# Four layers of a graph network: 22 gathered rows a node in place of 23, and a third neighbour per half selected by rank

## The chip, the cores and the metric

The kernel runs on one core of one Trainium2 chip. The metric is the device time of one execution in microseconds, as the median of several runs. The names of the engines are TensorE (PE), VectorE (DVE), ScalarE (ACT), GpSimd (POOL) and SyncE (SP).

## The reference

There are 8 graphs of 1024 nodes with 128 features, and an integer adjacency matrix for each. Four layers are applied one after the other, each on the normalized and rectified features, and each is added to x:

```
h = maximum(layernorm(x), 0);  x = x + L0(adj, h)
h = maximum(layernorm(x), 0);  x = x + L1(h, adj)
h = maximum(layernorm(x), 0);  x = x + L2(h, adj)
h = maximum(layernorm(x), 0);  x = x + L3(h, adj)
```

The change lies in L0, which takes for each node the elementwise maximum over its first 25 neighbours:

```
pri = -arange(N)
vals, idx = top_k(where(A != 0, pri, -inf), 25)
feats = where(valid, X[idx], -inf)
agg = feats.max(axis=2)                     # and 0 joins where degree <= 25
out = relu(concatenate([X, agg]) @ W + b)
```

L1, L2 and L3 are attention layers: softmax over the neighbours of leaky_relu(s1[i] + s2[j]), times the transformed features. L2 has four heads, the others one.

## The kernel before, in words

**Order of the work.** Everything is written by hand, engine by engine, with semaphores. `turn(b, more, more2)` is the program of one graph: the end of L0 for graph b, then attention layers 1, 2 and 3. Beside the attention of graph b, every engine does pieces of L0 of graph b+1 (if `more`) and of the masks, ranks and lists of graph b+2 (if `more2`). Where each piece stands is set by tables, keyed by (layer, step i), that `beside` looks up on each engine: `TURNS`, `RANKS`, `NEAR`, `CODES`, `LISTS`, `MAXIMA`, `ONE_HOTS` and `UNIT_MAXIMA`. Step -1 is ahead of a layer. In this document turn 0 is the one of graph 0, and so on to turn 7; turn 7 has nothing beside it, turn 6 nothing of a next-but-one graph.

**The first 25 neighbours, in two ways.** Adjacency is cut to the first 25 neighbours of each node (`mark_near`). Neighbours are packed by four into codes, and for each node the first `FIRST` rows of a table in memory are gathered, where a row holds the maximum over a subset of four neighbouring nodes. `FIRST` rows cover at least the first `FIRST` neighbours. GpSimd issues one indirect DMA for each of the rows of a tile of 128 nodes (`gather`, line 467), into one of three buffers. VectorE takes the maximum of a tile's rows (`take_maximum`): two passes of pairs (line 587) and a reduction (line 591). GpSimd may gather tile t only when the maximum of tile t - 3 is taken (`gather_free`). `MAXIMA` puts the maximum of tile 1 at (2, 0), tile 4 at (2, 14), tile 5 at (3, 1), tile 6 at (3, 7), and tile 7 stands in the next turn, ahead of the second half of the relu (line 875).

The neighbours number `FIRST` to 24 are selected by rank instead, `NP = S - FIRST` of them for each half of the nodes. One such piece is called a unit. `pick` (line 623, VectorE) writes the one-hot matrix of a rank, `unit` (line 1295, TensorE) multiplies the features, in three bf16 parts, by it (24 products of 512 columns into one bank of PSUM), and `fold` (lines 633 and 636, VectorE) takes it up into the maximum `aggT`. The one-hot matrices lie in parts of `edges` that are free at that time. `join` (line 645) brings both ways together after `turn_agg` (line 1322, TensorE) has transposed the gathered maxima. Graph 0 has numbers of its own (`FIRST_0 = 15`), which stay.

**An attention layer.** TensorE turns the features (line 1308), multiplies by the weights (line 1416) and spreads s1 over the partitions (line 1380). ScalarE makes rough edges from that (line 1092), VectorE marks them with the mask (lines 698 and 701 in layers 1 and 3, lines 710 and 712 in layer 2), and TensorE sums tile by tile (line 1470 in layers 1 and 3, lines 1478 and 1483 in layer 2). In layer 2 the heads go in two groups of two; the steps 0 to 7 are the first group, 8 to 15 the second. Step 0 of the sums goes through all tiles of edges, so it starts when VectorE has marked the last head of the group. At the start of a turn TensorE counts ranks of the next graph (line 1268, into `ps_acc`) ahead of the transposition of the gathered maxima.

Of the kernel before, what the change touches and what calls it, by code (L numbers as in the profile page):

```python
# [15 lines left out]
S = 25  # L16
FIRST = 23
FIRST_0 = 15
# [21 lines left out]
def graph_layers(nc, x, adj, w0, b0, w1, a1, w2, b2, a2, w3, a3, out):  # L40
# [16 lines left out]
    NP = S - FIRST  # L57
# [42 lines left out]
    MAXIMA = {(1, 2): 0, (2, 0): 1, (2, 3): 2, (2, 7): 3, (2, 14): 4, (3, 1): 5, (3, 7): 6}  # L100
    ONE_HOTS = {(1, 5): 0, (2, -1): 1, (2, 10): 2, (2, 12): 3}
    UNIT_MAXIMA = {(2, -1): 0, (3, 0): 3}
    HALF_NORMS = ((1, 6), (2, 13))
# [35 lines left out]
    with ExitStack() as ctx:  # L139
# [97 lines left out]

        unit_out = [ps_s[:, 0, :], ps_acc[:, 1, :], ps_s[:, 0, :], ps_s[:, 1, :]]

# [244 lines left out]
        def _(dve):  # L484
# [182 lines left out]
            def beside(b, layer, i, more2):  # L667
# [8 lines left out]
                if (layer, i) in UNIT_MAXIMA:  # L676
                    fold(b + 1, UNIT_MAXIMA[layer, i])
                if (layer, i) in ONE_HOTS:
                    pick(b + 1, ONE_HOTS[layer, i])
                if (layer, i) in MAXIMA:  # L680
                    take_maximum(b + 1, MAXIMA[layer, i])

            def attention(b, layer, more, more2):
# [104 lines left out]
                if more and layer == 2:  # L788
                    fold(b + 1, NP - 1)
                for g in range(1, HG):  # L790
# [457 lines left out]
        def _(pe):  # L1248
# [123 lines left out]
            def attention(b, layer, more, more2):  # L1372
# [12 lines left out]
                for half in range(int(layer == 1), 2):  # L1385
# [4 lines left out]
                    if more and not half:  # L1390
                        if layer == 2:
                            make_codes(b + 1, 5)

                            pe.wait_ge(rank_kept, 2 * (b + 1) * T + 12)
                            unit(b + 1, NP - 2)
                        else:
                            make_codes(b + 1, 7)

                            pe.wait_ge(rank_kept, 2 * (b + 2) * T)
                            unit(b + 1, NP)  # L1400
# [17 lines left out]
                for g in range(min(H, 2)):  # L1418
                    if more and g:

                        pe.wait_ge(unit_used, units(b + 1, NP - 1))
                    spread_s1(g)
# [8 lines left out]
                if more and layer == 2:  # L1431

                    pe.wait_ge(wh_sb, b * 24 + 16)
                    unit(b + 1, NP - 1)
                if more and layer == 3:
                    unit(b + 1, NP + 1)
                WJ = 2 * H * D1
                HG = H // GROUPS[layer]
                for i in range(GROUPS[layer] * T):
# [13 lines left out]
                    if i >= 2:  # L1453

                        pe.wait_ge(acc_used, n - 1)
                    if more and layer == 2 and i == 1:
                        pe.wait_ge(unit_used, units(b + 1, NP))
                    acc = ps_acc[:, i % 2, 0:2 * HG * D1]
# [160 lines left out]
```

## Time and profile before

| what | us |
|---|---|
| median of 3 runs | 2219.88 |
| lowest and highest | 2218.84, 2220.26 |
| the profiled execution | 2216.77 |
| its span in the trace | 2214.7 |

In the profiled execution TensorE was granted 0.816 of its full clock on the mean. A page of the profile gives busy time by engine, the chain of work that ended last, the costliest groups of instructions and the transfers. The idle time before a group is put down to what ended it. A wait matters only where the waiting engine is itself waited for; the chain in order of time is the view that tells this.

### The profile page before, as it was taken

Reading aid. Unit: us, or ns where it says so; the run is one execution under the profiler, and the core shown is the slowest. Engines: PE = TensorE matmul, PEld = TensorE weight load, DVE = VectorE, ACT = ScalarE, POOL = GpSimd, SP = SyncE. Lnnn points to the kernel's source line nnn. Section 1 sums busy time; section 2 is a strip of 40 time slices with the busy share of each in tenths; the row PEclk is TensorE's granted clock in tenths of the full one; section 3 lists DMA queues with packets and bytes.
Section 4 is the critical chain, followed back from the end, with each engine's and each line's share of the span. In section 5 each row is a group of like instructions: output and inputs, shape, how many; then the busy total and the mean of one; then the engine's idle time right before and its main releaser. Section 6 shows DMA issues by size and latency. Waiting matters only on the chain.

```text
span 2214.7 us, 49247 instructions
## 1 busy us (share of the span) xinstructions
PE 1562.4 (71%) x20011; PEld 1218.8 (55%) x20053; DVE 1606.8 (73%) x4037; ACT 1055.7 (48%) x2129; POOL 1537.7 (69%) x1422
## 2 busy tenths in 40 slices
PE   3978568767687587776678586875687767773576
PEld 2434447555466366565476364664475654662475
DVE  4887787667877777857976778667777678765564
ACT  3232556434744446435554437434554356433553
POOL 4787777777877778777787777777777777771000
PEclk7989789777898698787897788976887788885897
DMA  6355422333223322343313432233223432220000
GB/s 206 107 195 186 96 69 41 78 89 88 52 58 89 87 70 54 68 93 83 68 45 79 92 84 52 60 90 95 60 54 77 90 77 48 56 58 12 1 3 10
DMA packets 94965, 167.15 MB, mean 75 GB/s; under 512 B 26514, under 2 KB 59924, under 8 KB 92692
## 3 DMA queue, kind: packets, MB, share of 16 engines
q0 software_dynamic: 45056, 92.36, 20.1%
q1 hardware_dynamic: 49684, 71.65, 10.0%
q8 instruction: 158, 2.59, 0.5%
q14 instruction: 67, 0.55, 0.1%
HBM read 142.94 MB, written 20.97 MB: 74 GB/s over the span
## 4 chain that ended last, share of the span: by engine, by line
PE 31%; DVE 28%; POOL 18%; issue 11%; ACT 9%; DMA 2%; SPq 1%; DVEq 0%; POOLq 0%; ACTq 0%
POOL gathered L467 18%; PE ps_acc L1470 8%; ACT edges L1092 4%; PE ps_acc L1295 3%; PE ps_s L1268 3%; PE ps_acc L1416 3%; DVE edges L698 3%; DVE edges L701 3%; PE ps_acc L1478 3%; PE ps_x L1380 2%; DVE edges L710 2%; DVE part L774 2%; DVE gathered L587 1%; PE ps_s L1295 1%; DVE edges L712 1%
## 5 line engine op out<-in xcount | busy, mean ns | idle before, releaser
L467 POOL DMA_INDIRECT gathered<-h_table,index x1408 | 1535.2, 1090 | 464.6 <-issue 426.4
L1470 PE MATMUL ps_acc<-part,edges 128*128 128x129 bf16 x6144 | 448.2, 237 | 190.9 <-DVE edges L701 190.9
L1470 PEld LDWEIGHTS ps_acc<-part,edges 128*128 128x128 bf16 x6144 | 407.8, 106 | 223.7 <-issue 151.7
L1478 PE MATMUL ps_acc<-part,edges 128*128 128x66 bf16 x6144 | 310.0, 198 | 122.5 <-DVE edges L710 115.7
L1154 ACT ACTIVATE cols<-ps_acc,t_neg 128x33 f32<-128x33 f32 (+1 forms) x384 | 127.3, 338 | 554.2 <-PE ps_acc L1470 380.5
L1478 PEld LDWEIGHTS ps_acc<-part,edges 128*128 128x128 bf16 x6144 | 273.3, 101 | 140.4 <-issue 123.5
L1483 PE MATMUL ps_acc<-npart,mask 128*128 128x66 bf16 x3072 | 274.1, 201 | 0.4 <-issue 0.4
L1092 ACT ACTIVATE edges<-ps_x,s_steep 128x1024 bf16<-128x1024 f32 x224 | 236.0, 1119 | 58.1 <-PE ps_x L1380 44.3
L1031 ACT ACTIVATE h<-xc,shift,rstd 128x128 f32<-128x128 f32 x192 | 79.0, 483 | 214.5 <-DVE shift L510 214.5
L587 DVE TENSOR_TENSOR gathered<-gathered 128x1408 f32<-128x1408 f32 (+3 forms) x128 | 158.3, 1237 | 29.1 <-DMA gathered<-h_table,index 26.9
L1483 PEld LDWEIGHTS ps_acc<-npart,mask 128*128 128x128 bf16 x3072 | 170.9, 101 | 0.5 <-issue 0.5
L710 DVE TENSOR_TENSOR edges<-edges,mask 128x1024 bf16<-128x1024 bf16 x224 | 143.8, 688 | 32.4 <-ACT edges L1092 31.1
L815 DVE TENSOR_TENSOR cols<-cols 128x258 f32<-128x258 f32 (+1 forms) x128 | 45.9, 359 | 141.6 <-ACT cols L1154 125.7
L1308 PE MATMUL ps_x<-ident,h 128*128 128x128 f32 x256 | 65.4, 326 | 105.7 <-ACT h L1031 103.1
L1092 ACT ACTIVATE edges<-ps_s,s_steep 128x1024 bf16<-128x1024 f32 x128 | 137.8, 1208 | 0.0
L1154 ACT ACTIVATE cols<-ps_acc,t_pos 128x33 f32<-128x33 f32 (+1 forms) x384 | 126.9, 337 | 0.0
L1295 PE MATMUL ps_s<-edges,h_part 128*128 128x512 bf16 x483 | 124.1, 420 | 3.1 <-issue 2.7
L1268 PE MATMUL ps_s<-near,minus_one 128*128 128x256 bf16 x700 | 110.1, 291 | 1.8 <-ACT ranks L1065 1.8
L1308 PEld LDWEIGHTS ps_x<-ident,h 128*128 128x128 f32 x256 | 34.9, 147 | 134.5 <-issue 110.0
L1048 ACT ACTIVATE near<-ps_mask 128x1024 bf16<-128x1024 bf16 x64 | 66.0, 1031 | 86.9 <-PE ps_mask L1256 83.6
L1416 PE MATMUL ps_acc<-wr,hT 128*128 128x131 f32 (+1 forms) x384 | 98.2, 401 | 10.7 <-ACT wh L1113 9.2
L1268 PE MATMUL ps_s<-near,before 128*128 128x256 bf16 x200 | 59.6, 302 | 50.8 <-issue 44.0
(162 smaller groups left out, 2704.0 us busy)
## 6 DMA issues: line engine op xcount, KB each, us to landing
adj_in<-in_adj_dram SPq DMA_DIRECT2D x64, 512.0 KB
gathered<-h_table,index POOLq DMA_INDIRECT x1408
h_table<-edges SPq DMA_DIRECT2D x16, 1024.0 KB, 6.4
edges<-in_x_dram SPq DMA_DIRECT2D x8, 512.0 KB, 5.3
x_next<-h_table SPq DMA_DIRECT2D x32, 128.0 KB
h<-h_table SPq DMA_DIRECT2D x32, 128.0 KB, 3.2
x_next<-in_x_dram SPq DMA_DIRECT2D x8, 512.0 KB
out_dram<-xc SPq DMA_DIRECT2D x16, 256.0 KB, 2.9
```

The source lines that it names most:

```text
L467: nc.gpsimd.indirect_dma_start(out=gathered[:, t % SLOTS, k * C:(k + 1) * C], out_offset=None, in_=rows, in_offset=bass.IndirectOffsetOnAx ...
L587: step(nc.vector.tensor_tensor(rows[:, 0:pairs, :], rows[:, 0:pairs, :], rows[:, left - pairs:left, :], ALU.max))
L710: ins = nc.vector.tensor_tensor(edges[:, g, t, :], edges[:, g, t, :], mask[:, t, :], ALU.min)
L1092: nc.scalar.activation(edges[:, g, t, :], s1_row(k).rearrange("p a n -> p (a n)"), ACT.Relu, bias=s2_steep[:, at:at + 1], scale=STEEP).the ...
L1154: ins = nc.scalar.activation(halves[:, i % 4, s, g * D1:(g + 1) * D1], acc[:, g, s, :], ACT.Copy, scale=e[:, at:at + 1])
L1268: ins = nc.tensor.matmul(dst[:, r % 2, j % 2 * 2 * P:(j % 2 + 1) * 2 * P].rearrange("p (t n) -> p t n", t=2), minus_one[:, 0:1].to_broadca ...
L1295: ins = nc.tensor.matmul(unit_bank(b, u), h0_part[:, k, j, :], one_hot(b, half, u)[:, j, :], start=(j == k == 0), stop=(j == T - 1 and k = ...
L1308: ins = nc.tensor.transpose(ps_x[:, half, t % 4 * P:(t % 4 + 1) * P], src[:, t, :], ident[:, :])
L1416: nc.tensor.matmul(o, hT[:, t * P:(t + 1) * P], wr[layer][:, :], start=True, stop=True)\
L1470: ins = nc.tensor.matmul(acc[:, side * D1:(side + 1) * D1], edges[:, 2 * side, j, t * P:(t + 1) * P], part[:, k, at:at + D1], start=(j == ...
L1478: nc.tensor.matmul(acc[:, g * 2 * D1:(g + 1) * 2 * D1], edges[:, g0 + g, j, t * P:(t + 1) * P], part[:, k, at:at + 2 * D1], start=(j == g ...
L1483: ins = nc.tensor.matmul(acc_v[:, :, 1, :], mask[:, j, t * P:(t + 1) * P], npart[:, k, at:at + HG * D1].rearrange("p (h d) -> p h d", h=HG ...
```

## The change

`FIRST` goes from 23 to 22, so `NP` goes from 2 to 3 and each graph after the first has six units for four. Units 0 to 2 belong to the first half of the nodes, units 3 to 5 to the second. The second pass of the maxima takes 5 pairs for 6. Unit 0 stays ahead of the second half of the features in layer 2; units 1 and 2 stand together ahead of the sums of layer 2. Unit 3 stands ahead of the second half of the features in layer 3; units 4 and 5 stand together ahead of the sums of layer 3, unit 5 behind a wait for the fold of unit 3, whose bank it takes. Unit 1 now goes to the bank of step 0 and unit 2 to that of step 1.

```diff
-FIRST = 23
+FIRST = 22
...
-    ONE_HOTS = {(1, 5): 0, (2, -1): 1, (2, 10): 2, (2, 12): 3}
-    UNIT_MAXIMA = {(2, -1): 0, (3, 0): 3}
+    ONE_HOTS = {(1, 5): (0,), (2, -1): (1, 2), (2, 10): (3,), (2, 12): (4,), (3, -1): (5,)}
+    UNIT_MAXIMA = {(2, -1): 0, (3, 0): 4, (3, 1): 5}
...
-        unit_out = [ps_s[:, 0, :], ps_acc[:, 1, :], ps_s[:, 0, :], ps_s[:, 1, :]]
+        unit_out = [ps_s[:, 0, :], ps_acc[:, 0, :], ps_acc[:, 1, :], ps_s[:, 0, :], ps_s[:, 1, :], ps_s[:, 0, :]]
...
-                if (layer, i) in ONE_HOTS:
-                    pick(b + 1, ONE_HOTS[layer, i])
+                for u in ONE_HOTS[layer, i] if (layer, i) in ONE_HOTS else []:
+                    pick(b + 1, u)
...
                 if more and layer == 2:
-                    fold(b + 1, NP - 1)
+                    fold(b + 1, 1)
+                    fold(b + 1, 2)
...
                             pe.wait_ge(rank_kept, 2 * (b + 1) * T + 12)
-                            unit(b + 1, NP - 2)
+                            unit(b + 1, 0)
...
-                        pe.wait_ge(unit_used, units(b + 1, NP - 1))
+                        pe.wait_ge(unit_used, units(b + 1, 1))
                     spread_s1(g)
...
                     pe.wait_ge(wh_sb, b * 24 + 16)
-                    unit(b + 1, NP - 1)
+                    unit(b + 1, 1)
+                    unit(b + 1, 2)
                 if more and layer == 3:
-                    unit(b + 1, NP + 1)
+                    unit(b + 1, 4)
+
+                    pe.wait_ge(unit_used, units(b + 1, 4))
+                    unit(b + 1, 5)
...
-                    if more and layer == 2 and i == 1:
-                        pe.wait_ge(unit_used, units(b + 1, NP))
+                    if more and layer == 2 and i < 2:
+                        pe.wait_ge(unit_used, units(b + 1, 2 + i))
```

The orders below are of the steady turns. Line numbers of the changed kernel are up to five higher behind the edits. TensorE ahead of the sums of layer 2, before:

```order
L1380 MATMUL ps_x<-hT,wr 128x512 x2
L1380 MATMUL ps_s<-hT,wr 128x512 x2
L1424 MATMUL ps_small<-ident,top_s 4x128
L1426 MATMUL ps_small<-top_diag,one 128x4
L1295 MATMUL ps_acc<-edges,h_part 128x512 x24
L1256 MATMUL ps_mask<-ident_bf,adj_bf 128x128 x8
L1478 MATMUL ps_acc<-part,edges 128x66 x6
```

and with the change:

```order
L1381 MATMUL ps_x<-hT,wr 128x512 x2
L1381 MATMUL ps_s<-hT,wr 128x512 x2
L1425 MATMUL ps_small<-ident,top_s 4x128
L1427 MATMUL ps_small<-top_diag,one 128x4
L1296 MATMUL ps_acc<-edges,h_part 128x512 x48
L1257 MATMUL ps_mask<-ident_bf,adj_bf 128x128 x8
L1483 MATMUL ps_acc<-part,edges 128x66 x6
```

The 24 products of unit 1 have become 48, of units 1 and 2; the transposition of a mask (`ps_mask`) and the first sum (`part,edges`) follow as before.

VectorE at the same place, where it marks the second head of the first group, before:

```order
L712 SCALAR_TENSOR_TENSOR edges<-ps_x,wh,mask 128x1024 x4
L636 TENSOR_TENSOR aggT<-aggT,ps_acc 128x512
L710 TENSOR_TENSOR edges<-edges,mask 128x1024 x8
L587 TENSOR_TENSOR gathered<-gathered 128x1408
L587 TENSOR_TENSOR gathered<-gathered 128x768
L591 TENSOR_REDUCE agg<-gathered 128x128
```

and with the change:

```order
L712 SCALAR_TENSOR_TENSOR edges<-ps_x,wh,mask 128x1024 x4
L636 TENSOR_TENSOR aggT<-aggT,ps_acc 128x512 x2
L710 TENSOR_TENSOR edges<-edges,mask 128x1024 x8
L587 TENSOR_TENSOR gathered<-gathered 128x1408
L587 TENSOR_TENSOR gathered<-gathered 128x640
L591 TENSOR_REDUCE agg<-gathered 128x128
```

A second fold (`aggT<-aggT,ps_acc`) stands between the edges of the first head and those of the second, and the second pass of the maxima has 640 columns for 768.

VectorE ahead of layer 2, before:

```order
L565 TENSOR_SCALAR index<-top,first_row 128x24
L633 COPY aggT<-ps_s 128x512
L623 TENSOR_SCALAR edges<-ranks 128x4096
L721 TENSOR_TENSOR wh<-wh,b_all 128x1120
L724 TENSOR_REDUCE top_s<-wh 128x4
L726 TENSOR_SCALAR s_steep<-wh 128x32
```

and with the change:

```order
L565 TENSOR_SCALAR index<-top,first_row 128x24
L633 COPY aggT<-ps_s 128x512
L623 TENSOR_SCALAR edges<-ranks 128x4096 x2
L721 TENSOR_TENSOR wh<-wh,b_all 128x1120
L724 TENSOR_REDUCE top_s<-wh 128x4
L726 TENSOR_SCALAR s_steep<-wh 128x32
```

Two picks (`edges<-ranks`) for one stand ahead of the bias sum (`wh<-wh,b_all`).

## Rows read from the trace of the kernel before

**Rows 1.** Page: busy time of each engine.
```profile
PE 1562.4 (71%) x20011; PEld 1218.8 (55%) x20053; DVE 1606.8 (73%) x4037; ACT 1055.7 (48%) x2129; POOL 1537.7 (69%) x1422
```

**Rows 2.** Page, costliest groups: busy, mean ns, idle; then the tile `gathered`: minimum/median/maximum.
```profile
L467 POOL DMA_INDIRECT gathered<-h_table,index x1408 | 1535.2, 1090 | 464.6 <-issue 426.4
...
L467 POOL DMA_INDIRECT gathered<-h_table,index x1408: 940/947/7202, 29.2 to 2002.8; - x176
```

**Rows 3.** Chain that ended last, three windows: start us, us, what.
```profile
337.08 1.27 POOL gathered L467
...
723.93 3.97 DMA gathered<-h_table,index
...
1872.91 1.27 POOL gathered L467
```

**Rows 4.** Waits over the span: us in total, times, longest us.
```profile
DVE gathered L587 <- DMA gathered<-h_table,index: 26.9, 7, 11.0
...
PE ps_x L1322 <- DVE agg L591: 13.6, 2, 13.0
```

**Rows 5.** Timeline, turn 6: start us, us, engine; the idle time before in brackets.
```profile
1872.91 1.27 POOL L467 DMA_INDIRECT gathered<-h_table,index  x1 [1.22 <-DVE agg L591]
...
1908.42 1.21 DVE L623 TENSOR_SCALAR edges<-ranks 128x4096 bf16<-128x4096 f16 x1
...
1908.62 1.83 POOL L467 DMA_INDIRECT gathered<-h_table,index  x1 [0.30 <-issue]
...
2006.68 2.62 DVE L587 TENSOR_TENSOR gathered<-gathered 128x1408 f32<-128x1408 f32 x2 [11.02 <-DMA gathered<-h_table,index]
...
2010.83 1.12 PE L1322 MATMUL ps_x<-ident,agg 128*128 128x128 f32 x4 [12.96 <-DVE agg L591]
```

**Rows 6.** Timeline, VectorE: relu of the second half, at the start of turns 1, 2, 3, 6.
```profile
478.32 0.69 DVE L875 SCALAR_TENSOR_TENSOR xc<-ps_s,x_next 128x512 f32<-128x512 f32 x1 [1.25 <-PE ps_s L1327]
...
734.86 0.69 DVE L875 SCALAR_TENSOR_TENSOR xc<-ps_s,x_next 128x512 f32<-128x512 f32 x1 [1.25 <-PE ps_s L1327]
...
990.32 0.69 DVE L875 SCALAR_TENSOR_TENSOR xc<-ps_s,x_next 128x512 f32<-128x512 f32 x1 [1.25 <-PE ps_s L1327]
...
1758.40 0.69 DVE L875 SCALAR_TENSOR_TENSOR xc<-ps_s,x_next 128x512 f32<-128x512 f32 x1 [1.25 <-PE ps_s L1327]
```

**Rows 7.** Turn 3, start of layer 2; two windows: busy by engine, then PEclk.
```profile
1072.40 1.33 DVE L721 TENSOR_TENSOR wh<-wh,b_all 128x1120 f32<-128x1120 f32 x1 [0.60 <-ACT wh L1113]
...
1076.74 5.13 PE L1295 MATMUL ps_acc<-edges,h_part 128*128 128x512 bf16 x23 [0.16 <-issue]
...
1094.41 0.68 DVE L636 TENSOR_TENSOR aggT<-aggT,ps_acc 128x512 f32<-128x512 f32 x1
...
1095.84 0.49 PE L1478 MATMUL ps_acc<-part,edges 128*128 128x66 bf16 x6 [13.52 <-DVE edges L710]
...
1095.00:1100.00 5.00, 4.05 (x63) 3.44 (x63) 5.00 (x10) 0.00 (x0) 4.01 (x4) 0.56 0.61 156
1100.00:1105.00 5.00, 4.90 (x87) 3.62 (x88) 4.93 (x6) 3.35 (x9) 3.17 (x4) 1.00 0.33 41
```

**Rows 8.** Groups of VectorE by form: the second pass of the maxima.
```profile
L587 DVE TENSOR_TENSOR gathered<-gathered 128x768 f32<-128x768 f32 x56 | 53.6, 958 | 1.9
```

**Rows 9.** Turn 3, start of layer 3: timelines.
```profile
1168.93 0.17 DVE L724 TENSOR_REDUCE top_s<-wh 128x1 f32<-128x8 f32 x1 [3.40 <-ACT wh L1113]
...
1179.36 0.68 DVE L633 COPY aggT<-ps_s 128x512 f32<-128x512 f32 x1
...
1182.66 0.81 PE L1470 MATMUL ps_acc<-part,edges 128*128 128x129 bf16 x6 [4.24 <-DVE edges L701]
...
1194.48 4.76 PE L1470 MATMUL ps_acc<-part,edges 128*128 128x129 bf16 x48
...
1199.52 2.93 PE L1470 MATMUL ps_acc<-part,edges 128*128 128x129 bf16 x48
...
1199.94 0.74 DVE L664 TENSOR_SCALAR mask<-ranks 128x2048 bf16<-128x2048 f16 x1 [2.35 <-ACT cols L1154]
```

## The prediction

> **What bounds the kernel now.** I read the busy shares first, then the chain that ended last in order of time, then the waits, and last the timelines of two places. No engine is full: VectorE is the busiest with 73%, TensorE has 71%, GpSimd 69% [rows 1]. GpSimd's share is nearly all row gathers. One issue takes 0.947 us (median) and 0.30 us pass before the next (426.4 us over 1408 issues) [rows 2], so GpSimd is occupied for 1.25 us an issue, 1.39 us on the mean (0.30 plus a mean issue of 1090 ns), and 184 gathers fill about 256 us of a turn. The question is whether anybody waits for them.
>
> The chain answers by stretch [rows 3]. It runs through GpSimd from 337 to 724 us, then leaves it, and comes back at 1872.91 us, where a gather waited 1.22 us for VectorE to free a buffer. In between, for four and a half turns, it runs through TensorE, VectorE and ScalarE. The waits say the same [rows 4]: VectorE stands 26.9 us for gathered rows in all, in the seven turns that gather, and 11.02 us of that is one wait, at 2006.68 [rows 5]. TensorE, which comes next, waits for the maxima's result only twice, 13.6 us in all, and 12.96 us of it is that same place; the other is 0.64 us (13.6 less 12.96), at the end of turn 1. In the other turns TensorE is then still counting ranks, so VectorE's other six waits, 15.9 us or 2.6 each, cost nothing. The cause of the exception is in the code: turn 6 has no next-but-one graph to rank, so TensorE is through early and the gathers are last.
>
> A turn here goes from one relu of the second half (line 875) to the next [rows 6]: 256.54 us for turn 1, 255.46 for turn 2, then 768.08 for turns 3 to 5, 256.03 each. Turn 2 began 0.5 us late against the others and was 0.6 us short: something takes such a shift in. TensorE's granted clock changes between 0.50 and 1.00 (1.2 and 2.4 GHz) at given places of a turn, as near 1099.4 us, since the window from 1095 to 1100 has 0.56 and the next 1.00 [rows 7]. Work that spans such a change and starts a little later has more of itself at full clock. I take that as the reason, which the rows suggest and don't prove.
>
> **The change, part by part.** *Gathers.* 56 issues go (one in each of 8 tiles of 7 graphs), 70 us of GpSimd at 1.25. In turns 0 to 5 that buys nothing but the 0.64 us above, which the turn would swallow like other small shifts: 0. In turn 6 the path starts again at the maximum of tile 1 in layer 2 (GpSimd's wait at 1872.91) and has four tiles to gather after it: 4 x 1.25 = **-5.0 us**; at the mean rate it would be -5.6. It fits into VectorE's wait of 11.02 us, so what bounds there afterwards is still the gather, with about 6 us to spare.
>
> *Maxima.* The second pass takes 5 pairs, 640 columns, for 768 (958 ns) [rows 8]; in proportion that is 0.16 us less. Two of them lie on turn 6's path: **-0.3**. Elsewhere they are beside it.
>
> *Selection on TensorE.* Two more units a turn, 24 products of 512 columns each, 5.13 us at full clock [rows 7]. In layer 2 the added one stands right behind the old one, in front of a wait of 13.52 us for VectorE's edges. It takes 5.1 of the 13.5: 0. If that cover were gone, the price would be 5.1 a turn. In layer 3 the added one waits for the fold of unit 3, done at 1180.04, and ends some 5 us later [rows 9]. TensorE now starts its sums at 1182.66 and then goes at VectorE's pace, six products (0.81 us) for each tile of edges, until shortly before 1194.48 [rows 9]. Starting 3 us later it finds finished tiles and catches up: 0. Behind the new wait on TensorE's queue are the mask turn of one tile and the first sum. ScalarE, who takes the mask, gets it 1 to 2 us later and next waits for that sum anyway.
>
> *Selection on VectorE.* The picks (1.21 us) [rows 5] are added in front of layers 2 and 3. The idle time there is 0.60 us in layer 2 and 3.40 in layer 3 [rows 7, 9]. The rest in layer 2, 0.6 us, delays only the bias sum, and the exponentials' inputs wait for TensorE's spreads behind it: 0, with 0.6 as the upper end. The fold added in layer 3 meets 2.35 us of idle time at 1199.94: 0. The fold added in layer 2 does not: it stands between two rows of edge work, VectorE has no gap there, and TensorE waits for what follows. The existing fold starts at 1094.41 and the next operation at 1095.01, so **+0.6 us** a turn.
>
> How often is it paid? In turn 6 once, since it comes before the maximum that restarts the gathers. In turns 0 to 5 between 0 and 3.6 us. I take one 0.6 us, because a shift of that size in turn 2 was taken in: **+1.2** in all.
>
> *Picks against gathers.* A gather issued with a pick running took 1.83 us for 0.947 [rows 5], 0.9 us more. Turn 6's path gets one more pick, in front of layer 3: **+0.9**. The Trainium skill, "SBUF — State Buffer", section "Who interferes with whom", says that a VectorE instruction in a two-port mode holds the pair of ports it shares with GpSimd and the later one fully blocks. By that rule the term could be the pick's whole 1.2 us, and the sum 0.3 us higher.
>
> **Sum:** -5.0 - 0.3 + 1.2 + 0.9 = -3.2 us. The profiled execution took 2216.77 us (span 2214.7), 3.1 below the median of 2219.88; it would come to 2213.6, and the median to 2216.7. A measurement can tell about 0.2% from no change, 4.4 us (2215.4 to 2224.3), so my forecast is: no change that can be told.
>
> **The rivals.** *A larger gain at the end.* If the issues saved go at the mean rate (-5.6), the pick costs nothing, the maxima save 0.3, turns 0 to 5 take in every fold and only turn 6's 0.6 is left, that is -5.3. Turn 7 begins earlier against its changes of clock; a block of 48 products took 4.76 us at half clock and 2.93 at full [rows 9], so up to 1.8 more: 2212.8. For it: the shifts taken in. Against: a shift can be taken in this way too, and then the gain shrinks.
>
> *TensorE stays fast in layer 3.* The added unit fills time in which TensorE idled, and if the granted clock is then 1.00 when the second sum begins (4.76 us for 2.93 says that most of it ran at half), each turn saves up to 1.8 us: six turns, -10.8 more, 2205.9. Against: TensorE would be paced by VectorE again from about 1188 to 1193, and after such a stretch it was at half clock before. The Trainium skill, "TensorE: Matmul & The Clock Gate", section "Part 1: The HAM clock gate", has it that "the default state is throttled, and activity releases the throttle". By that rule this case is possible; the paced rows are why it gets little.
>
> *The clock rises later in layer 2* (the other side). TensorE's first sum starts at 1095.84, and the clock goes from 0.50 to 1.00 near 1099.4 [rows 7]. The fold moves the start to 1096.4. If the chip then grants full clock only after the sum, the spread that ScalarE's next edges wait for, and the second sum, run at half. Priced by the block above, 1.8 us a turn; over six turns +10.8, so 2227.5, or about 2222 if the turns take half of it in. It decides as soon as the rise comes after the first sum has ended, near 1101 in turn 3. For it: the start now coincides with the stretch that brought the rise. Against: only 0.6 us of shift.
>
> *The gathers bound every turn*: 56 x 1.39 = 78 us less, 2142. GpSimd is nearly continuous, which speaks for it; two waits of TensorE in seven turns speak against it.
>
> **How the numbers follow.** The forecast has 0.48 (with the case that all seven folds count, -0.2, inside it), the larger gain at the end 0.24, TensorE fast in layer 3 0.08, gathers everywhere 0.02, the later clock 0.18. Faster: 0.24 + 0.08 + 0.02 = 0.34; the same 0.48; slower 0.18. The range runs from 2208, below the larger gain, to 2226, which takes in most of the later clock; it leaves out 2205.9 and 2142 and the full 2227.5, under 0.2. The forecast's own range is 2214 to 2221: fold once or seven times, the issues at 1.25 or 1.39, the pick at 0 to 1.2.
>
> **What would show it.** GpSimd about 77 us less busy or waiting; in turns 1 to 5 long waits of gathers for VectorE's maxima, about 10 us a turn, and almost no wait of VectorE for gathered rows; turns 3 to 5 still 256 us from relu to relu; in turn 6 VectorE's wait down from 11.0 to 6 or 7 us. Two units back to back in layer 2, then TensorE idle for 8 to 9 us. It is wrong if the turns change by more than half a microsecond each, if TensorE's first sum in layer 3 ends later than VectorE's last edges, or if the granted clock at the start of layer 2's sums is not 0.50 for about the same time.

## The result and the profile after

The changed kernel takes **2213.97 us** (median of 20 runs, 2211.08 to 2217.09); the kernel before took 2218.83 beside it (20 runs, 2214.49 to 2221.44). The ratio is 0.998, with a 95% interval of 0.9974 to 0.9987: 4.9 us less by the medians, a gain that the interval tells from none, and just about the 0.2% that the prediction took as the least to be told. The forecast was 2216.7, its own range 2214 to 2221.

The page of the changed kernel, busy shares and the group of the gathers (line numbers have moved by one from 790 on, by five from 1440 on):

```profile
PE 1627.9 (74%) x20347; PEld 1240.9 (56%) x20389; DVE 1626.9 (74%) x4065; ACT 1055.4 (48%) x2129; POOL 1480.1 (67%) x1366
...
L467 POOL DMA_INDIRECT gathered<-h_table,index x1352 | 1477.6, 1093 | 517.4 <-issue 407.2
```

Against [rows 1, 2]: 56 gathers fewer, GpSimd 57.6 us less busy, TensorE 65.5 us more, VectorE 20.1 more. The time GpSimd gained, it waits. The waits over the whole span say for whom:

```profile
POOL gathered L467 <- DVE agg L591: 83.3, 8, 11.9
...
DVE gathered L587 <- DMA gathered<-h_table,index: 8.2, 1, 8.2
```

GpSimd stands 83.3 us (12.2 before) for buffers that VectorE's maxima free, 11.9 us a turn in the middle turns, ahead of tile 4. VectorE's seven waits for rows [rows 4] have become one, in turn 6. So the first reading held: in turns 0 to 5 nobody waits for the gathers.

Timeline of VectorE, relu of the second half at the start of turns 1, 2, 3, 6 and 7, beside [rows 6]:

```profile
477.92 0.69 DVE L876 SCALAR_TENSOR_TENSOR xc<-ps_s,x_next 128x512 f32<-128x512 f32 x1 [1.25 <-PE ps_s L1328]
...
733.90 0.69 DVE L876 SCALAR_TENSOR_TENSOR xc<-ps_s,x_next 128x512 f32<-128x512 f32 x1 [1.25 <-PE ps_s L1328]
...
989.90 0.69 DVE L876 SCALAR_TENSOR_TENSOR xc<-ps_s,x_next 128x512 f32<-128x512 f32 x1 [1.25 <-PE ps_s L1328]
...
1757.90 0.69 DVE L876 SCALAR_TENSOR_TENSOR xc<-ps_s,x_next 128x512 f32<-128x512 f32 x1 [1.25 <-PE ps_s L1328]
...
2009.67 0.69 DVE L876 SCALAR_TENSOR_TENSOR xc<-ps_s,x_next 128x512 f32<-128x512 f32 x1 [2.17 <-PE ps_s L1328]
```

Turns 2 to 5 are 256.00 us each, turn 1 255.98. Turn 6 is 251.77 (2009.67 less 1757.90) for 256.51 before: -4.7. What follows the relu at 2009.67 takes 202.1 us for 199.8, so the profiled execution gives 2.3 back: its span is 2211.8 for 2214.7. In the eight traces below that gather 22 rows this end takes 200.9 to 203.1 us, but in the four with 23 rows it takes 201.9 to 202.7: it is the trace of the kernel before that stands apart, and not the row count.

**Inside a turn of 256.00** much has moved. Start of layer 2 in turn 3, TensorE's timeline and two windows (columns as in [rows 7]):

```profile
1076.40 10.31 PE L1296 MATMUL ps_acc<-edges,h_part 128*128 128x512 bf16 x47 [0.16 <-issue]
...
1096.31 0.49 PE L1483 MATMUL ps_acc<-part,edges 128*128 128x66 bf16 x6 [9.16 <-DVE edges L710]
...
1100.92 2.72 PE L1381 MATMUL ps_x<-hT,wr 128*128 128x512 f32 x4
```

```profile
1095.00:1100.00 5.00, 3.68 (x58) 3.29 (x59) 5.00 (x9) 0.00 (x0) 0.00 (x0) 0.50 0.30 102
1100.00:1105.00 5.00, 5.00 (x72) 3.46 (x71) 4.40 (x5) 2.14 (x6) 0.00 (x0) 0.75 0.02 3
```

Counted from the turn's relu, the first sum starts 0.9 us later than in [rows 7] (106.41 for 105.52), but the granted clock goes from 0.50 to 1.00 at 112.56 for 109.08. The window from 1100 has 0.75 for 1.00, and the spread that ScalarE waits for takes 2.72 us for 1.96. VectorE's mask edges then lie 1.6 us behind those of before. The rival "the clock rises later" did happen. It is not unit 2 that brings it: in the trace with that unit cut short, below, the clock falls at 95.6 us and not at 102.3, and still rises at 112.6. The fold is what is left: from the first fold's start to the next edges VectorE takes 1.38 us for 0.60, and with the fold later, below, the rise is early again.

Layer 3 of the same turn, TensorE (unit 5, then the second sum and the first ranks), and the stretch before the next relu:

```profile
1184.76 2.54 PE L1296 MATMUL ps_s<-edges,h_part 128*128 128x512 bf16 x11
...
1193.97 2.94 PE L1475 MATMUL ps_acc<-part,edges 128*128 128x129 bf16 x48
...
1199.96 0.27 PE L1269 MATMUL ps_s<-near,before 128*128 128x256 bf16 x1
...
1218.13 3.47 PE L1328 MATMUL ps_s<-w_sb,hT 128*128 128x128 f32 x16
1221.39 3.20 PE L1475 MATMUL ps_acc<-part,edges 128*128 128x129 bf16 x48
```

```profile
1185.00:1190.00 5.00, 4.63 (x49) 3.12 (x47) 4.90 (x8) 1.97 (x2) 3.97 (x4) 1.00 0.15 43
...
1215.00:1220.00 5.00, 5.00 (x48) 4.78 (x46) 4.62 (x14) 2.48 (x4) 3.78 (x5) 0.85 0.30 70
```

The second sum takes 2.94 us where it took 4.76 [rows 9]: TensorE is fast in layer 3, which was another rival. The ranks begin 210.06 us after the relu, 1.9 us earlier than before (211.98; 1202.30 in that trace). But this turn has a stretch at half clock, 1218.5 to 1221.9, that turn 3 of before does not have (turn 1 of before has it at the same place, 228.5 to 232.0 us after its relu): L1328's 16 products take 3.47 us for 2.05, the 48 sums behind them 3.20 for 2.93. That is 1.7 us given back, and by the relu both turns are even. Just ahead of the fall TensorE had run the bias, 16 products of a single row (L1334, 1216.15 to 1218.20); in the kernel before they stand 1.9 us later in the turn.

The end of turn 6, beside [rows 5]:

```profile
2001.57 2.48 DVE L587 TENSOR_TENSOR gathered<-gathered 128x1408 f32<-128x1408 f32 x2 [8.21 <-DMA gathered<-h_table,index]
...
2005.59 1.11 PE L1323 MATMUL ps_x<-ident,agg 128*128 128x128 f32 x4 [10.02 <-DVE agg L591]
```

VectorE's wait fell from 11.02 to 8.21 us. From the restart of the gathers behind the maximum of tile 1 to the last issue's end it is 125.5 us for 130.8 (-5.3); the restart comes 1.0 us later in the turn, and the stretch from the last issue's end to the relu takes 10.8 us for 11.2. These three are the -4.7.

### The profile page after: what moved, and what is told of

Same layout as the page of the kernel before. It is cut to its first block, busy times and chain, and to the rows that moved or that the text cites. A ratio compares the mean times of both kernels' runs of the same rounds, so it can differ in the third digit from the quotient of the medians.

```text
span 2211.8 us, 49933 instructions
## 1 busy us (share of the span) xinstructions
PE 1627.9 (74%) x20347; PEld 1240.9 (56%) x20389; DVE 1626.9 (74%) x4065; ACT 1055.4 (48%) x2129; POOL 1480.1 (67%) x1366
## 4 chain that ended last, share of the span: by engine, by line
PE 39%; DVE 34%; ACT 11%; issue 10%; POOL 4%; DMA 1%; SPq 1%; DVEq 0%; POOLq 0%; ACTq 0%
PE ps_acc L1475 9%; ACT edges L1093 4%; POOL gathered L467 4%; PE ps_acc L1483 4%; PE ps_acc L1417 4%; DVE edges L698 3%; DVE edges L701 3%; PE ps_s L1269 3%; PE ps_acc L1296 3%; PE ps_x L1381 3%; DVE part L774 3%; PE ps_s L1296 2%; PE ps_acc L1488 2%; DVE gathered L587 2%; DVE edges L712 2%
## 5 line engine op out<-in xcount | busy, mean ns | idle before, releaser
L467 POOL DMA_INDIRECT gathered<-h_table,index x1352 | 1477.6, 1093 | 517.4 <-issue 407.2
L1475 PE MATMUL ps_acc<-part,edges 128*128 128x129 bf16 x6144 | 416.4, 229 | 146.5 <-DVE edges L701 145.6
L1475 PEld LDWEIGHTS ps_acc<-part,edges 128*128 128x128 bf16 x6144 | 384.8, 102 | 170.3 <-issue 108.8
L1483 PEld LDWEIGHTS ps_acc<-part,edges 128*128 128x128 bf16 x6144 | 271.5, 101 | 107.8 <-DVE aggT L636 65.5
L1296 PE MATMUL ps_s<-edges,h_part 128*128 128x512 bf16 x651 | 173.7, 432 | 18.1 <-DVE aggT L633 14.9
L587 DVE TENSOR_TENSOR gathered<-gathered 128x1408 f32<-128x1408 f32 (+3 forms) x128 | 150.9, 1179 | 10.4 <-DMA gathered<-h_table,index 8.2
L816 DVE TENSOR_TENSOR cols<-cols 128x258 f32<-128x258 f32 (+1 forms) x128 | 45.9, 359 | 137.2 <-ACT cols L1155 109.5
L1296 PEld LDWEIGHTS ps_s<-edges,h_part 128*128 128x128 bf16 x672 | 71.0, 109 | 113.4 <-issue 39.3
## 6 DMA issues: line engine op xcount, KB each, us to landing
out_dram<-xc SPq DMA_DIRECT2D x16, 256.0 KB, 2.7
```

Source lines behind the costliest of these rows:

```text
L467: nc.gpsimd.indirect_dma_start(out=gathered[:, t % SLOTS, k * C:(k + 1) * C], out_offset=None, in_=rows, in_offset=bass.IndirectOffsetOnAx ...
L587: step(nc.vector.tensor_tensor(rows[:, 0:pairs, :], rows[:, 0:pairs, :], rows[:, left - pairs:left, :], ALU.max))
L1296: ins = nc.tensor.matmul(unit_bank(b, u), h0_part[:, k, j, :], one_hot(b, half, u)[:, j, :], start=(j == k == 0), stop=(j == T - 1 and k = ...
L1475: ins = nc.tensor.matmul(acc[:, side * D1:(side + 1) * D1], edges[:, 2 * side, j, t * P:(t + 1) * P], part[:, k, at:at + D1], start=(j == ...
L1483: nc.tensor.matmul(acc[:, g * 2 * D1:(g + 1) * 2 * D1], edges[:, g0 + g, j, t * P:(t + 1) * P], part[:, k, at:at + 2 * D1], start=(j == g ...
```

## The experiments

Each ran timed beside the kernel before; ratios are to those runs. That kernel's median was 2219.55 beside the first four, 2226.71 beside the next four, 2231.31 beside the next three and 2218.41 beside the last. The versions with 22 gathers lay between 2204 and 2215 in every group, so a ratio of the second or third group looks larger than the same time in the first. The groups ran on different chips; whether that is the reason wasn't tried. Where different groups are compared the text says so. "Turns" are those of the profiled executions, relu to relu.

### The gathers alone

```diff
-                for k in range(FIRST_0 if b == 0 else FIRST):
+                for k in range(FIRST_0 if b == 0 else FIRST - 1):
...
-                left = FIRST_0 if is_first(b) else FIRST
+                left = FIRST_0 if is_first(b) else FIRST - 1
```

> The kernel before, with 22 gathers per node and no unit more (the neighbour of rank 22 is left out of the maxima of graphs 1 to 7). Theory P (the turns are pinned: TensorE's clock changes take small shifts in, and gathers bound only the end of turn 6): turns 2 to 5 stay at 256.0 us from relu to relu, turn 6 falls from 256.5 by 5 to 6, and the whole by 3 to 6 us (ratio 0.9975 to 0.9985). Rival G (the gathers set the pace of every turn): every turn 10 to 11 us shorter, the whole 70 us or more (0.968). Rival C (the units added by the change cost 1 to 2 us a turn and hide a larger gain of the gathers): turns 2 to 5 each 1 to 2 us shorter than 256.0, the whole 10 to 15 us shorter (0.994).

Measured: 2204.0 us, ratio 0.9928 (0.9912 to 0.9943), 15.5 us less. Turn 6 is 249.64, turns 2 to 5 253.91, 255.00, 253.59, 255.00: 254.4 on the mean for 255.9 before (255.45 and three of about 256), 1.5 us less each, where the prediction gave nothing. The profiled execution took 2208.5, 4.5 us above its kernel's median, and that of before lies 2 to 3 below its own, so the medians show more than these turns. Turns 2 to 5 gain nothing from a wait of TensorE for rows, for there was none. The granted clock differs. Turn 4 begins at the same place against the clock's changes in both traces (the first fall is 3.27 and 3.28 us after the relu); up to the sums of layer 3 TensorE is some 0.1 us ahead; then the clock comes back at 204.65 us after the relu, for 208.08 before. The second sum of layer 3, without the change and with the gathers alone:

```profile
1450.49 4.76 PE L1470 MATMUL ps_acc<-part,edges 128*128 128x129 bf16 x48
```

```profile
1449.86 3.21 PE L1470 MATMUL ps_acc<-part,edges 128*128 128x129 bf16 x48
```

From there TensorE is 1.6 us ahead, and after the next rise, at 249.0 us for 252.5, it is 2.4 ahead, which is the turn's gain (253.59 for 256.00). So an edit that took away no wait of TensorE bought 6 us over turns 2 to 5, by way of the clock. What gave the first 0.1 us isn't settled: the edit takes rows from GpSimd, and it also shortens VectorE's second pass of the maxima (825 ns for 958, eight in a turn), and the two were not tried apart.

### One and six operations of VectorE in layer 2, in the kernel before

```diff
                     fold(b + 1, NP - 1)
+                    dve.wait_ge(unit_used, units(b + 1, NP))
+                    for _ in range(1):
+                        step(nc.vector.tensor_tensor(aggT[:, 0:512], aggT[:, 0:512], aggT[:, 0:512], ALU.max))
+                        step.settle()
```

The second kernel has range(6).

> The kernel before, with one more VectorE maximum of 128x512 (about 0.6 us, writes what was there) behind the fold ahead of the sums of layer 2, where the change puts its second fold. Theory P: turns 2 to 5 at 256.0 us as before, the whole longer by 0 to 1.5 us. Rival A (costs on the chain add up): turns 2 to 5 at 256.6, the whole 4.2 us longer. Rival C (in the changed kernel a later rise of the clock in layer 2 was cancelled by a faster layer 3, which is missing here): turns 2 to 5 at 257 to 258.5, the whole 8 to 16 us longer.

> The kernel before, with six such VectorE maxima in place of one, about 3.7 us, at the same place. Rival A: every turn 3.7 us longer, the whole 25 us. Theory P: a delay of this size can't be taken in wholly; turns come out longer by a fixed amount near 3.4 us, all equal from turn 2 on, the whole 20 to 25 us longer; or, if more is taken in, 256.0 again.

Measured: one, 2226.92 us, 1.0036 (1.0021 to 1.0051); six, 2253.27 us, 1.0143 (1.0127 to 1.0159). Turns 2 to 5 are 257.7 on the mean with one, 261.3 with six. The one operation takes 0.73 us up to the next, the six 4.36 (not the 3.7 expected), so +1.8 us for 0.73 and +5.5 for 4.36. Both profiled executions lie above their kernels' medians, by 5.2 and 2.7 us. By the medians the cost is 7.4 and 33.7 us over seven turns, 1.1 and 4.8 a turn. With one, full clock in layer 2 comes at 112.3 to 113.2 us after the relu for 109.08, as in the changed kernel. So a small delay there is not taken in; it costs 1.5 to 2.5 times itself, by the mechanism of the third rival. The large one costs little more than itself.

### The selection alone

The changed kernel, 23 rows gathered again (the 23rd is then both gathered and selected).

```diff
-FIRST = 22
+FIRST = 23
...
-    NP = S - FIRST
+    NP = S - FIRST + 1
```

> The changed kernel with 23 rows gathered per node again, all three neighbours per half still selected by rank: the other half of the change, against the kernel before. The 23rd row is gathered and selected both, so nothing is left out. The gathers alone were worth -15.5 us (ratio 0.9928, some -1.5 us in each of turns 2 to 5 and -5 in turn 6), the whole change -4.9. Theory A (the two halves add; the change's small result is the gain of the gathers, eaten by the selection): this kernel is slower than before by 15.5 - 4.9 = 10.6 us, ratio near 1.005, turns 257 to 258 us, full clock in layer 2 near 112.5 us after the relu for 109. Theory B (turns are held at 256.0 us and the halves don't add): turns 1 to 5 stay at 256.0, turn 6 comes to 256.5 + 0.6 + 0.9 = 258.0 at most, ratio 1.000 to 1.001. Theory C (the prediction's own terms): +0.6 once in turns 0 to 5, +1.5 in turn 6, 2.1 us, ratio 1.001, and VectorE's wait for gathered rows in turn 6 near 11 us again. B and C differ from each other only in turns 1 to 5 and can't be told apart by the ratio.

Measured: 2220.89 us beside 2218.41, ratio 1.0007 (0.9998 to 1.0017). Turns 1 to 5 are 255.81, 256.82, 255.21, 256.06, 255.91, mean 255.96; turn 6 is 257.17. So A fell. B and C can't be told apart by the time; B has turns 1 to 5 right on the mean, though not each. The halves don't add. The gathers alone are worth 15.5 us, the selection alone costs 1.6 (0.07%) to 2.5, which would leave 13 or more, and the whole change has 4.9 (three groups, with the kernel before at 2219.55, 2218.41 and 2218.83). End of turn 6, VectorE's timeline:

```profile
2007.64 2.62 DVE L587 TENSOR_TENSOR gathered<-gathered 128x1408 f32<-128x1408 f32 x2 [13.44 <-DMA gathered<-h_table,index]
```

The wait is 13.4 where C expected 11. VectorE is ready 235.5 us after the relu, in this kernel as in the changed one; before it was 237.3. That is the faster layer 3: in the trace below whose layer 3 is slow again, with unit 5 cut short, VectorE is ready at 237.4. It explains why the change left 8.2 us of waiting and not 6 or 7. Its 13.44 less 8.21 is 5.2 us, and turn 6 itself is 5.4 us shorter with 22 rows than with 23 (257.17 for 251.77): near the prediction's -5.0 and -0.3. Without the selection the same step is larger: turn 6 has 249.64 for 256.51, 6.9 us less.

### The added units one by one

Unit 5 (layer 3), then unit 2 (layer 2), cut to one product; the second has `u == 2`.

```diff
-                for j in range(T):
-                    for k in range(3):
+                few = not is_first(b) and u == 5
+                for j in range(1 if few else T):
+                    for k in range(1 if few else 3):
```

> The changed kernel, with 1 product in place of 24 in unit 5 (so the neighbour of rank 24 is wrong for the second half of the nodes). Theory W (unit 5's products keep TensorE at full clock into the sums of layer 3, which gives 1.6 us a turn): the rise near 194 us after the relu goes back to 204 to 208, turns 2 to 5 come out 1 to 2 us longer, 257 to 258, the whole 7 to 12 us above the changed kernel. Rival P: turns stay at 256.0. Rival L (24 products less are simply less work): turns shorter.

> The changed kernel, with 1 product in place of 24 in unit 2 (the neighbour of rank 24 is wrong for the first half). The unit's 5.1 us lie in TensorE's wait of 9 us, so by theory R, W and P alike turns 2 to 5 stay within 0.3 us of 256.0 and the whole within 2 us of the changed kernel, with the clock falling near 95 us after the relu in place of 102. Rival V (the added products in layer 2 matter through the clock): turns differ by 1 us or more.

Measured: 2213.53 us, 0.9942 (0.992 to 0.9965), and 2214.75, 0.995 (0.9932 to 0.9969); turns 1 to 5 256.0 in both, turn 6 252.45 and 252.95. Both units are hidden, as predicted. (A turn that stays at 256.0 shows this only in part, since it takes in small shifts; the row above in which TensorE still stands 9.16 us behind both units, waiting for VectorE's edges, shows it for unit 2.) Without unit 5's products the clock in layer 3 comes back at 207.84 us after the relu, near the 208.06 of before, and the stretch at half clock from 228.6 to 232.0 is gone. Its window in layer 3 has 0.50 where the one above has 1.00 (the turn starts at 987.99 here):

```profile
1185.00:1190.00 5.00, 2.34 (x20) 1.56 (x18) 4.90 (x8) 0.00 (x0) 3.78 (x5) 0.50 0.46 144
```

The turn is 256.0 either way. So the rival "TensorE stays fast in layer 3" came true and was worth nothing in these turns.

### The fold later

The second fold of layer 2 behind all edge rows of the layer's start, as the prediction named it as the one piece that isn't covered.

```diff
                     fold(b + 1, 1)
-                    fold(b + 1, 2)
                 for g in range(1, HG):
                     mark_edges(g, range(T))
+                if more and layer == 2:
+                    fold(b + 1, 2)
```

> The changed kernel, with the fold of unit 2 put behind the edges of the second head in layer 2 in place of ahead of them, so that the first sum may start 0.6 us earlier. Theory R (the extra fold moves the start of the first sum past the point from which the clock's rise comes one step later; e2 paid 1.8 us a turn for that): the clock rises near 109 us after the relu in place of 112.6, turns 2 to 5 come out 1.5 to 2 us shorter, 254 to 254.6, and the whole 9 to 13 us below the changed kernel. Rival P (the turns are pinned at 256.0 whatever a small delay does): turns 2 to 5 stay at 256.0, the whole within 1.5 us of the changed kernel.

Measured: 2205.99 us, 0.9904 (0.9887 to 0.9922). The clock in layer 2 rises at 108.1 to 109.8 again, and turns 2 to 5 are 254.70, 255.56, 254.32, 254.59: 1.2 us less each than the changed kernel's. Turn 6 is 252.91. Moving 0.7 us of VectorE's work takes 8 us off the changed kernel's 2213.97 (in another group), 5.8 of it in the profiled turns 1 to 6. In its own group the two kernels with a unit cut short, whose turns are the changed kernel's, took 2213.53 and 2214.75.

### The maximum that GpSimd waits for, earlier

GpSimd's 11.9 us a turn are a wait for the maximum of tile 1. These four move it, at MAXIMA, from the start of layer 2 into layer 1.

```diff
-    MAXIMA = {(1, 2): 0, (2, 0): 1, (2, 3): 2, ...
+    MAXIMA = {(1, 2): 0, (1, 5): 1, (2, 3): 2, ...
```

> The changed kernel, with the maximum of tile 1 of the next graph taken by VectorE at step 5 of layer 1 in place of step 0 of layer 2, so that GpSimd need not wait 11.9 us there in each turn. Theory P: turns 1 to 5 at 256.0 as before; in turn 6 VectorE's wait of 8.2 us for gathered rows goes to 0 and turn 6 is up to 8 us shorter; the whole 5 to 8 us below the changed kernel (ratio to the kernel before 0.994 to 0.996). Rival D: the maximum, 4 us of VectorE, is late for something at its new place and turns 1 to 5 grow by up to 4 us each; the whole is 10 to 20 us longer than the changed kernel. Rival N: turn 6 shortens, and turn 7 gives most of it back through the clock (it gave back 2.3 of 4.7 us in the changed kernel): the whole within 3 us of the changed kernel.

> The changed kernel with both moves: the fold of unit 2 behind the edges (e5) and the maximum of tile 1 at step 5 of layer 1 (e4). Theory R: the two add up, -8 for turn 6 and -9 to -13 for the others: about 2194 us against 2219.5 of before (ratio 0.987 to 0.990). Rival P: only e4's -8, about 2206 (0.9935).

> The changed kernel with the maximum of tile 1 at step 3 of layer 1 alone. The second fold still stands ahead of the edges, so the first sum starts near 106.5 us after the relu and the clock rises near 112.6: turns 2 to 5 at 256.0, turn 6 about 243.4, the whole about 2206. If turns come out near 255 here as well, the fold's place is not what decides.

> The changed kernel with the fold of unit 2 behind the edges (as in e5) and the maximum of tile 1 at step 3 of layer 1, where VectorE is idle for 3.8 us, in place of step 5, where it delayed layer 2 by 1.6 us (e4, e8). Theory R (the clock in layer 2 rises near 109 us after the relu if the first sum starts by about 106.3, else near 112.6): the first sum starts near 106.0, turns 2 to 5 average 254 to 255.2, turn 6 about 243 to 245, the whole 8 to 14 us below the changed kernel with nothing else moved, that is 2196 to 2202. Rival P (the end gain only): turns at 256.0, 2206.

| kernel | us | ratio (95%) | turns 2 to 5 | turn 6 |
|---|---|---|---|---|
| (1, 5): 1 | 2205.83 | 0.9935 (0.9922 to 0.9948) | 256.0 | 243.39 |
| (1, 5): 1 and the fold later | 2206.95 | 0.9912 (0.9895 to 0.993) | 256.0 | 243.33 |
| (1, 3): 1 | 2205.65 | 0.9892 (0.9875 to 0.991) | 256.00 | 243.29 |
| (1, 3): 1 and the fold later | 2207.06 | 0.9895 (0.9877 to 0.9913) | 256.0 | 245.52 |

Turn 6 gains 8.4 us on the changed kernel's in three of them and 6.3 in the last, TensorE's wait for the last maximum falls to 1.73 us and VectorE's for rows is gone. The other turns don't move. The two good moves don't add: with both, either the clock in layer 2 rises late again (112.6, for the move to (1, 5) delays layer 2 itself), or it rises early (109.5 with (1, 3)) and the turn is 256.0 all the same. Both kernels with the fold later are misses: the first for the expectation that the moves add (2194), the second for the one that an early rise makes a short turn (2196 to 2202). GpSimd's wait is in part only moved: in turn 3 it stands 11.4, 7.7, 10.2 and 3.9 us in the four kernels, some 234 us after the relu, and VectorE waits for no rows behind it. From the third kernel, end of turn 6:

```profile
1993.43 2.48 DVE L587 TENSOR_TENSOR gathered<-gathered 128x1408 f32<-128x1408 f32 x2
...
1997.45 1.11 PE L1323 MATMUL ps_x<-ident,agg 128*128 128x128 f32 x4 [1.73 <-DVE agg L591]
...
2001.53 0.69 DVE L876 SCALAR_TENSOR_TENSOR xc<-ps_s,x_next 128x512 f32<-128x512 f32 x1 [2.17 <-PE ps_s L1328]
```

The first kernel also shows how a shift is taken in. Its maximum in layer 1 puts VectorE 1.64 us behind the changed kernel's turn 3; over the turn that becomes 0.87, 0.44, 0.10 and 0.09, and the turn is 256.0 again. The first of these steps can be read: the first sum of layer 2 starts at 108.05 us for 106.41, but the clock rises at 112.47 for 112.56, so less of the work behind it is done at half clock.

### The same move in the kernel before

```diff
-    MAXIMA = {(1, 2): 0, (2, 0): 1, ...
+    MAXIMA = {(1, 2): 0, (1, 3): 1, ...
```

> The kernel before (23 gathers, four units) with the maximum of tile 1 at step 3 of layer 1. If the gathers lag only because that maximum comes late, the wait of 11 us in turn 6 shrinks here too: gathers of graph 7 then end up to 11 us earlier and turn 6 takes 246 to 250 us, the whole 6 to 11 us below the kernel before (0.995 to 0.9975). Rival G23: with 23 gathers GpSimd is busy without a gap for a whole turn (184 x 1.39 = 256 us), so freeing the buffer earlier buys 1 to 2 us only: turn 6 at 254 to 256, ratio 0.998 to 1.0.

Measured: 2224.6 us, 0.9974 (0.9959 to 0.999), turn 6 254.31 and VectorE's wait there 7.04 us. With 23 rows GpSimd has little to wait for: its wait at the maximum of tile 1 is gone and its last issue ends 2.0 us sooner in the turn (243.3 for 245.3), so an earlier buffer gives turn 6 2.2 us and not 8. The profiled execution has one turn of 262.11 among turns of 256; the clock falls in it 57.8 us after the relu, for 68.0 in the turn before. It does so in turn 6 too, whose first sum of layer 2 then starts at 108.8 us for 105.5, so the 2.2 us are not a clean measure. The move pays with the change, not without it.

## Why the prediction came out as it did

The time lies in the range, 2.7 us below the forecast, at the very edge of the forecast's own range (2214) and between it and "a larger gain at the end" (2212.8). The mechanism of turn 6 held. Two of the steps for turns 0 to 5 did not, and that the time came near all the same is in part luck. That a turn can take a small shift in was the prediction's guess, and the whole change bears it out; each half of the change by itself, or a delay of the fold's size, does not.

- **Gathers, -5.0, and maxima, -0.3, in turn 6:** held as a mechanism; the size depends on what stands beside. From the restart to the last issue it is 4.7 us less with the third selected neighbour in both kernels (125.5 for 130.2), and 6.3 less without it (124.5 for 130.8). Turn 6 as a whole is 5.4 and 6.9 us shorter.
- **Gathers in turns 0 to 5, nothing:** true of waits, and true of the changed kernel, whose turns 1 to 5 stay at 256.0. Not true of the edit by itself, which makes turns 2 to 5 1.5 us shorter each. The step looked at who waits for whom, and left out that a shift of 0.1 us can bring a rise of the clock forward, here from 208.1 to 204.7 us after the relu.
- **Fold in layer 2, +0.6, paid once in turns 0 to 5:** failed. Taken from a shift of 0.5 us that turn 2 took in, it was generalised to a step of every turn. An operation of that size at that place costs 1.8 us a turn in the kernel before (1.1 by the medians), every turn. The third rival was right on its mechanism, and on its price (1.8) by the profiled turns; its condition ("the rise comes after the first sum has ended", near 1101) came about at 1102.5. It had 0.18. In the changed kernel the turns pay nothing for it and stay at 256.0. Two things could make up for it, the full clock in layer 3 and the gathers' own gain, and either is enough: with 23 rows and the full clock in layer 3 (the selection alone) the turns are 256.0 on the mean, and with 22 rows and the half clock there (unit 5 short) they are 256.0. With both they are still 256.0.
- **TensorE in layer 3:** the units are hidden, as said. "Against: TensorE would be paced by VectorE again, and after such a stretch it was at half clock before" failed: unit 5 now runs up to 1187 and TensorE stays at full clock through the sums. The price, 1.8 us, is what the second sum shows (4.76 to 2.94); the gain that was to come of it did not in turns 1 to 5, 1.7 us of it going back in the half-clock stretch before the relu. The Trainium skill, "TensorE: Matmul & The Clock Gate", section "Part 1: The HAM clock gate", has it that activity releases the throttle. Here the trace agrees in the window from 1185 to 1190: more products, and 1.00 for 0.50.
- **Pick on the gathers, +0.9:** not settled. From the restart to the last issue turn 6 has 124.5 us with the gathers alone and 125.5 with the pick too, which is +1.0; but with 23 rows it has 130.8 without the pick and 130.2 with it. (The second added pick, ahead of layer 2, stands before the restart.)
- **Turn 6 as a whole:** -4.7 for the expected -5.0 - 0.3 + 0.6 + 0.9 = -3.8. The fold and what comes with it cost 1.0 us there and not 0.6; the gathers and the pick together gave 5.3 for 4.1, and the end of the turn 0.4 for 0.3. VectorE's wait fell to 8.2 and not to 6 or 7, since VectorE is ready 1.8 us sooner.
- **Turn 7:** was given as unchanged in the forecast. It took 2.3 us more in the profiled execution. So it did in every other trace, with 22 rows or 23 (1.1 to 3.3 more), so the change need not be the cause; the kernel before may have had a short turn 7 in its one trace.

**Why 256.0.** In each of the fourteen traces all changes of the granted clock lie on one even grid through the whole execution (the time between any two is a whole number of one and the same step, to 0.002 us), and 256.00 us is a whole number of its steps. In turns 2 to 5 of the changed kernel each change comes at the same time after the relu, to 0.02 us: the rise in layer 2 at 112.56 four times, the one in layer 3 at 194.48. So these turns repeat each other against the clock exactly, and a shift within a turn meets a change that doesn't move with it. The turns that are not 256.0 fit the grid in groups: with one operation more each two turns are 515.4 us (258.53 and 256.89), with six three turns are 785.1, with the gathers alone two are 508.6 (255.00 and 253.59), all whole numbers of steps. This can be why 0.7 us costs 1.8 and a gain vanishes: the length goes from one such fit to another. It is read from the traces alone, for no run moved the grid.

It also tells apart two turns that the start of the first sum doesn't. A first sum that starts 106.17 us after the relu was followed by the rise at 109.8 (fold later, turn 4), one at 106.22 by a rise at 112.3 (unit 5 short). The grid lies 1.0 us later in the first of these turns (first fall at 4.01 us after the relu, for 3.04), so against the grid the sum starts sooner there.

**What stays open.** Which length a schedule settles at can't be told beforehand from these runs. It is not the rise in layer 2 alone, for with the maximum at (1, 3) and the fold later the rise is early and the turn 256.0, where the fold later alone has 253.9 to 255.6. It is not the clock in layer 3 alone, for unit 5 cut short turns that around and moves nothing.

**The best version.** Five kernels that compute the whole lie at 2205.7 to 2207.1, some 8 us under the changed kernel's 2213.97 in another group, and 14 to 26 under the kernel before beside them (14 in the first group, where that kernel took 2219.55). The simplest is the change with the maximum of tile 1 at (1, 3).

## What to carry to other kernels

Where the clock of an engine follows its activity, a wait table shows what an edit can gain in the stretch where that wait ends last, but not what it does elsewhere: price each small delay at the start of a busy stretch both as taken in and at full against half clock, and let the spread of the two widen the range. Where a loop's turns are all of one length to a hundredth, compare the times of the clock's changes in each turn before you take a gain or a cost as zero. Measure both halves of an edit apart before adding them; here -15.5 and +2 made -5. When an engine gets lighter, look at once at what it now waits for: GpSimd's new 11.9 us a turn named the move that made the change worth 14 us.

## What the runs showed of the hardware

- A TensorE change of clock can multiply or take in a delay of VectorE. In profiled turns, 0.7 us more at the start of layer 2 gave 1.8 us a turn and 4.4 us gave 5.5; 1.64 us more in layer 1 gave nothing.
- The changes of TensorE's clock come on an even grid through the whole execution, and a loop's turns can fall in with it: 256.00 us four times over in the changed kernel, with each rise and fall at the same place of the turn.
- TensorE can fall to half clock with its timeline full: the window from 1215 to 1220 above has 5.00 us busy and 0.85, and in the kernel before 1.00. With unit 5 cut short the stretch is gone. Whether unit 5's products brought it, or the earlier place of the 16 one-row products ahead of the fall, wasn't tried.
- A gather's issue is long beside masks as beside picks. In turn 6 of the changed kernel five masks (two bf16 inputs each) run back to back on VectorE, and the issue that begins with them, in the chain of waits, takes 3.90 us for a median of 0.945:

```profile
1886.65 3.09 DVE L710 TENSOR_TENSOR edges<-edges,mask 128x1024 bf16<-128x1024 bf16 x5
```

```profile
1886.86 3.90 POOL gathered L467
```

In the trace with the maximum of tile 1 at (1, 5) the same five masks run 2.2 us later, from 1888.89 to 1891.98:

```profile
1889.78 3.23 POOL L467 DMA_INDIRECT gathered<-h_table,index  x1 [0.30 <-issue]
```

This issue began later beside them and took 3.23 us. Both issues end 1.0 us behind the last mask, so they seem to go by the masks' end. The Trainium skill, "SBUF — State Buffer", section "Who interferes with whom", says that a VectorE instruction with two inputs in SBUF contends with GpSimd's reads; the trace agrees with that. The page also has such an instruction as one that did not stall DMAs; these rows differ from it, if the overlap is the cause, which wasn't tried by itself.

The kernel before moved between 2218 and 2231 us from one group of runs to the next, each on another chip, while the versions at 256.0 us a turn with the maximum of tile 1 moved stayed within 2204 and 2210 in every run. Why wasn't tried.
